# Key norms, gates and key-key products of a chunked delta rule, rearranged between VectorE, TensorE, ScalarE and GpSimd

## The diff under test

- The gates are projected first, by 8 matmuls of 32 columns, and the q, k, v projections have 384 columns. ScalarE copies the gates out, TensorE transposes them before the third projection, and VectorE computes all decays before it copies its two parts of q, k, v. Some constants move to the start of VectorE's queue, and the scaling of `w_out` moves behind the masks in GpSimd's.
- The norms of k and q are taken apart: VectorE sums and inverts those of k, TensorE sums the squares of q. The tables of Sigmoid and Sqrt are loaded at other places. `wz` gets its value part before k is scaled.
- The 7 columns of key-key products are packed behind one another (224 columns, 8 deep), with one operand read from a copy of k in PSUM for all but the first; TensorE sums them in two groups, of 2 and of 5 columns. VectorE scales the first group before the solve, and the second after its first column. Two matmuls that keep TensorE busy are added before these sums.
- GpSimd's order becomes `bdm`, the diagonal, key part of `wz`, `kd`, then `qn` and the 8 `amp` products; before, `qn` and two `amp` products came first.

```diff
--- before.py
+++ after.py
@@ -44,8 +44,9 @@
...
-    RHS_AT = 2
     DIAGONALS_AT = 5
+    KK_NEAR = 2
+    WARM_KK = 2
     FACTORS_AFTER = (0, 0, 1, 1, 2, 1, 1, 2)
...
@@ -213,9 +221,8 @@
             bdm = gb("bdm", [P, N, C, C])
...
-            lm = gb("lm", [P, N, C, C])
             am = gb("am", [P, N, C, C])
-            tmp = gb("tmp", [P, max(D, DH * N * (C - 1))])
+            tmp = gb("tmp", [P, D])
...
@@ -240,7 +247,15 @@
...
-            lm_psum = bank(5).rearrange("p (n i j) -> p n i j", n=N, j=C)
+            pairs_at = [N * sum(C - 1 - i for i in range(j)) for j in range(C)]
+            PAIRS, NEAR = pairs_at[C - 1], pairs_at[KK_NEAR]
+            kkp = tb1[:, TB - DH * PAIRS:TB].rearrange("p (d c) -> p d c", d=DH)
+            kn_psum = bank(0).rearrange("p (d n i) -> p d n i", d=DH, i=C)
+            def column(flat, j):
+                return flat[:, pairs_at[j]:pairs_at[j + 1]].rearrange("p (n i) -> p n i", n=N)
+            lm_psum = bank(5)[:, 256:256 + PAIRS]
...
@@ -584,9 +599,6 @@
             root(s_var, NT, mv[:, :, 1], 0, rstd[:, :], s_rstd)
-            pool.wait_ge(s_gates, 1)
-            pool.wait_ge(s_w, 16 * NWA)
-            link(pool.tensor_tensor(w_out_sb[:, :], w_out_sb[:, :], rows[:, 0, :], ALU.mult))
...
@@ -598,26 +610,28 @@
...
+            pool.wait_ge(s_gates, 1)
+            pool.wait_ge(s_w, 16 * NWA)
+            link(pool.tensor_tensor(w_out_sb[:, :], w_out_sb[:, :], rows[:, 0, :], ALU.mult))
             n3 = "p d (n i) -> p n i d"
             q4, k4 = (t[:, :, :].rearrange("p d (n i) -> p d n i", i=C) for t in (qn, kn))
+            pool.wait_ge(s_decay, 1)
+            pool.tensor_tensor(bdm[:, :, :, :], dm[:, :, :, :], gl[:, 1, :].rearrange("p (n i) -> p n i", i=C).unsqueeze(3).broadcast_to([P, N, C, C]), ALU.mult).then_inc(s_rhs, 1)
+            diagonal = gdiag[:, :, :, :].rearrange("p n k r -> p n (k r)")[:, :, DH:DH * R:R + 1]
+            pool.tensor_copy(diagonal, gm[:, :, C - 1:C].broadcast_to([P, N, DH])).then_inc(s_gdiag, 1)
+            pool.wait_ge(s_kn, 1)
+            pool.tensor_tensor(wz[:, :, :, DH:R], kn[:, :, :].rearrange(n3, i=C),
+                               bgm[:, :, :].unsqueeze(3).broadcast_to([P, N, C, DH]), ALU.mult).then_inc(s_rhs, 1)
+            pool.tensor_tensor(kd[:, :, :, :], kn[:, :, :].rearrange(n3, i=C),
+                               dm[:, :, C - 1, :].unsqueeze(3).broadcast_to([P, N, C, DH]), ALU.mult).then_inc(s_kd, 1)
             pool.wait_ge(s_qraw, 1)
             pool.wait_ge(s_rnorm, 1)
             link(pool.tensor_tensor(qn[:, :, :], q_raw[:, :, :], ss[:, 1, :].unsqueeze(1).broadcast_to([P, DH, L]), ALU.mult))
-            pool.wait_ge(s_kn, 1)
             for d in range(DH):
-                if d == RHS_AT:
-                    pool.wait_ge(s_decay, 1)
-                    pool.tensor_tensor(bdm[:, :, :, :], dm[:, :, :, :], gl[:, 1, :].rearrange("p (n i) -> p n i", i=C).unsqueeze(3).broadcast_to([P, N, C, C]), ALU.mult).then_inc(s_rhs, 1)
-                    pool.tensor_tensor(wz[:, :, :, DH:R], kn[:, :, :].rearrange(n3, i=C),
-                                       bgm[:, :, :].unsqueeze(3).broadcast_to([P, N, C, DH]), ALU.mult).then_inc(s_rhs, 1)
-                    pool.tensor_tensor(kd[:, :, :, :], kn[:, :, :].rearrange(n3, i=C),
-                                       dm[:, :, C - 1, :].unsqueeze(3).broadcast_to([P, N, C, DH]), ALU.mult).then_inc(s_kd, 1)
-                    diagonal = gdiag[:, :, :, :].rearrange("p n k r -> p n (k r)")[:, :, DH:DH * R:R + 1]
-                    pool.tensor_copy(diagonal, gm[:, :, C - 1:C].broadcast_to([P, N, DH])).then_inc(s_gdiag, 1)
                 pool.tensor_tensor(amp[:, d], q4[:, d].unsqueeze(3).broadcast_to([P, N, C, C]),
                                    k4[:, d].unsqueeze(2).broadcast_to([P, N, C, C]), ALU.mult).then_inc(s_amp, 1)
@@ -727,26 +741,29 @@
             act.wait_ge(s_cols, 1)
             act.wait_ge(s_xnT, 1)
             act.activation(hT[:, :], bank(2), ACT.Identity, scale=scale_shift[:, 1:2], bias=scale_shift[:, 0:1]).then_inc(s_hT, 1)
+            act.activation(pause[:, :], scale_shift[:, 0:1], ACT.Sigmoid)
+            act.wait_ge(s_gproj, 1)
+            act.activation(gates[:, :, :, :].rearrange("p s g h -> p g s h"),
+                           psum[0:L, NSEG - 1, 0:NSEG * 2 * H].rearrange("p (g s h) -> p g s h", g=NSEG, s=2), ACT.Copy).then_inc(s_graw, 1)
+            act.wait_ge(s_glanes, 1)
+            for i in range(2):
+                act.activation(gl[:, i, :], bank(6)[:, i * L:(i + 1) * L], ACT.Sigmoid, bias=bias_sb[:, i:i + 1]).then_inc(s_gates_out, 1)
             for g in (0, 2):
                 act.wait_ge(s_proj, g + 1)
-                src = psum[0:L, 2 * g:2 * g + 2, :]
                 act.activation(qkv[:, :, 2 * g:2 * g + 2, :].rearrange("p s g d -> p g s d"),
-                               src[:, :, 0:3 * D].rearrange("p g (s d) -> p g s d", s=3), ACT.Copy).then_inc(s_qkv_act, 1)
-                act.activation(gates[:, :, 2 * g:2 * g + 2, :].rearrange("p s g d -> p g s d"),
-                               src[:, :, 3 * D:3 * D + 2 * H].rearrange("p g (s d) -> p g s d", s=2), ACT.Copy).then_inc(s_qkv_act, 1)
-            act.activation(pause[:, :], scale_shift[:, 0:1], ACT.Sigmoid)
+                               psum[0:L, 2 * g:2 * g + 2, 0:3 * D].rearrange("p g (s d) -> p g s d", s=3), ACT.Copy).then_inc(s_qkv_act, 1)
+            act.activation(pause[:, :], eps_wide[:, 0, 0:1], ACT.Sqrt)
             for i in range(2):
                 act.wait_ge(s_lanes, i + 1)
                 act.activation(sq[:, i].rearrange("p d t -> p (d t)"), bank(i), ACT.Square).then_inc(s_sq, 1)
-            act.wait_ge(s_lanes, 3)
-            for i in range(2):
-                act.activation(gl[:, i, :], bank(2)[:, i * L:(i + 1) * L], ACT.Sigmoid, bias=bias_sb[:, i:i + 1]).then_inc(s_gates_out, 1)
             act.wait_ge(s_ss, 1)
-            act.activation(ss[:, :, :], ss[:, :, :], ACT.Sqrt).then_inc(s_norm, 1)
+            act.activation(ss[:, 0, :], ss[:, 0, :], ACT.Sqrt).then_inc(s_norm, 1)
             act.activation(q_raw[:, :, :].rearrange("p d t -> p (d t)"), bank(1), ACT.Copy).then_inc(s_qraw, 1)
+            act.wait_ge(s_kn, 1)
+            act.activation(bank(0), kn[:, :, :].rearrange("p d t -> p (d t)"), ACT.Copy).then_inc(s_knp, 1)
+            act.wait_ge(s_ss, 2)
+            act.activation(ss[:, 1, :], ss[:, 1, :], ACT.Sqrt).then_inc(s_norm, 1)
             act.wait_ge(s_vz, 1)
@@ -921,8 +938,16 @@
...
-            link(dve.memset(lm[:, :, :, :], 0.0))
+            dve.wait_ge(s_ident, 1)
+            link(dve.tensor_copy(ident_bf[:, :], ident[:, :]))
...
             dve.wait_ge(s_x, 16)
...
@@ -952,66 +977,59 @@
             link(dve.tensor_scalar(rows[:, 2, :], rows[:, 2, :], 1.0, None, ALU.add))
             dve.sem_inc(s_gates, 1)
-            dve.wait_ge(s_ident, 1)
-            link(dve.tensor_copy(ident_bf[:, :], ident[:, :]))
...
-            for g in (1, 3):
-                dve.wait_ge(s_proj, g + 1)
-                src = psum[0:L, 2 * g:2 * g + 2, :]
-                dve.tensor_copy(qkv[:, :, 2 * g:2 * g + 2, :].rearrange("p s g d -> p g s d"),
-                                src[:, :, 0:3 * D].rearrange("p g (s d) -> p g s d", s=3)).then_inc(s_qkv_dve, 1)
-                dve.tensor_copy(gates[:, :, 2 * g:2 * g + 2, :].rearrange("p s g d -> p g s d"),
-                                src[:, :, 3 * D:3 * D + 2 * H].rearrange("p g (s d) -> p g s d", s=2)).then_inc(s_qkv_dve, 1)
-            for i in range(2):
-                dve.wait_ge(s_sq, i + 1)
-                dve.tensor_reduce(ss[:, i, :], sq[:, i].rearrange("p d t -> p t d"), AX, ALU.add).then_inc(s_ssum, 1)
-            dve.wait_ge(s_ssum, 2)
-            link(dve.tensor_scalar(ss[:, :, :], ss[:, :, :], L2_EPS * L2_EPS, None, ALU.max))
-            dve.sem_inc(s_ss, 1)
             dve.wait_ge(s_gates_out, 2)
             a, bt = (gl[:, i, :].rearrange("p (n i) -> p n i", i=C) for i in range(2))
             flat = dm[:, :, :, :].rearrange("p n i j -> p n (i j)")
-            def decay(k):
+            for k in range(1, C):
                 link(dve.tensor_tensor(flat[:, :, k * C:C * C:C + 1], flat[:, :, (k - 1) * C:(C - 1) * C:C + 1], a[:, :, k:C], ALU.mult))
-            for k in range(1, C - 2):
-                decay(k)
-            dve.wait_ge(s_norm, 1)
-            link(dve.reciprocal(ss[:, :, :], ss[:, :, :]))
-            dve.sem_inc(s_rnorm, 1)
-            link(dve.tensor_tensor(kn[:, :, :], bank(0).rearrange("p (d t) -> p d t", d=DH), ss[:, 0, :].unsqueeze(1).broadcast_to([P, DH, L]), ALU.mult))
-            dve.sem_inc(s_kn, 1)
-            for k in range(C - 2, C):
-                decay(k)
             link(dve.tensor_tensor(gm[:, :, :], dm[:, :, :, 0], a[:, :, 0:1].broadcast_to([P, N, C]), ALU.mult))
             link(dve.scalar_tensor_tensor(bgm[:, :, :], gm[:, :, :], -1.0, bt, ALU.mult, ALU.mult))
```

(96 more changed lines are left out.)

## What the kernel has to compute

```
qkv = (x @ Wqkv.T).reshape(B, T, 3, H, DH)          # H = 16, DH = 8
q, k, v = _l2norm(qkv[:, :, 0]), _l2norm(qkv[:, :, 1]), qkv[:, :, 2]
alpha = jax.nn.sigmoid(x @ Wg.T + bg)
beta = jax.nn.sigmoid(x @ Wb.T + bb)
def step(S, inp):                                    # a scan over T = 512
    Sk = jnp.einsum('bhij,bhj->bhi', S, k_t)
    S = a * (S - b * Sk[..., :, None] * k_t[..., None, :]) + b * v_t[..., :, None] * k_t[..., None, :]
    o = jnp.einsum('bhij,bhj->bhi', S, q_t)
    return (S, o)
```

## Where the time went without the edit

| | value |
|---|---|
| time, median of 3 runs | 236.94 us |
| the profiled execution, its own time | 238.7 us |
| span of its cores | 229.9 to 237.0 us |
| mean granted TensorE clock of its cores | 0.892 to 0.931 |
| core shown (the slowest, core 3) | span 237.0 us, clock 0.892 |
| busy: TensorE, VectorE, ScalarE, GpSimd | 84%, 68%, 40%, 49% |
| chain that ended last: TensorE, VectorE, issue, ScalarE, DMA, GpSimd | 44%, 41%, 5%, 4%, 3%, 1% |

### One profiled run, no edit

How to read it: one execution, slowest core, us unless ns; L and a number is a source line. 1 busy time by engine, 2 the same in 40 slices (tenths; PEclk the granted TensorE clock), 3 DMA queues, 4 the chain that set the end, 5 groups by cost and what they waited for, 6 DMA issues and landing times.

```text
span 237.0 us, 3575 instructions; the slowest of 8 cores (229.9 to 237.0 us)
## 1 busy us (share of the span) xinstructions
PE 198.4 (84%) x1233; PEld 125.7 (53%) x1233; DVE 160.9 (68%) x357; ACT 94.9 (40%) x179; POOL 116.5 (49%) x202
## 2 busy tenths in 40 slices
PE   6597166999999886986887978898866999999994
PEld 6454112434579775852322333333422399999992
DVE  3274899999699965052677778778795156893870
ACT  2035401000020017224536878678765646333320
POOL 1223299697599994022016566566556337460000
PEclk9679655999999998578897999999995599999999
DMA  5300000000000000020480531011101240003301
GB/s 108 95 0 0 1 0 3 0 1 0 0 0 3 0 0 0 3 89 3 140 179 14 170 120 47 9 38 46 44 6 42 63 120 0 0 3 86 95 1 44
DMA packets 10994, 9.32 MB, mean 39 GB/s; under 512 B 1328, under 2 KB 9408, under 8 KB 10976
## 3 DMA queue, kind: packets, MB, share of 16 engines
q1 hardware_dynamic: 10688, 8.69, 13.6%
q10 hardware_dynamic: 288, 0.39, 0.7%
HBM read 7.82 MB, written 1.26 MB: 38 GB/s over the span
## 4 chain that ended last, share of the span: by engine, by line
PE 44%; DVE 41%; issue 5%; ACT 4%; DMA 3%; POOL 1%; DVEq 0%; ACTq 0%; POOLq 0%
DVE negm L1118 11%; PE psum L1589 5%; DVE sh L1040 4%; DVE sprod L1038 4%; PE psum L1343 3%; PE psum L1524 3%; PE psum L1484 3%; PE psum L1553 3%; DMA wmod_sb<-wmod 3%; PE psum L1555 3%; PE psum L1554 3%; PE psum L1303 3%; DVE tb L1021 2%; DVE lm L1012 2%; PE psum L1509 2%
## 5 line engine op out<-in xcount | busy, mean ns | idle before, releaser
L1118 DVE TENSOR_REDUCE negm<-psum 128x1 f32<-128x512 f32 x64 | 41.4, 686 | 12.3 <-PE psum L1484 10.4
L839 ACT ACTIVATE ex<-psum 128x1024 f32<-128x1024 f32 x32 | 32.4, 1022 | 9.1 <-PE psum L1509 9.0
L1553 PE MATMUL psum<-h_hi,w_hi 128*128 128x256 f32 x72 | 26.0, 361 | 0.0
L1221 DVE TENSOR_TENSOR hid<-psum,ex 128x256 f32<-128x256 f32 x36 | 14.6, 421 | 15.2 <-ACT ex L877 14.9
L1484 PE MATMUL psum<-ks,qs 64*128 64x512 bf16 x64 | 22.9, 396 | 1.4 <-DVE negm L1118 0.5
L1524 PE MATMUL psum<-ex,v_ext 128*32 128x256 f32 x256 | 23.0, 435 | 0.2
L877 ACT ACTIVATE ex<-psum 128x256 f32<-128x256 f32 x36 | 13.7, 383 | 21.3 <-PE psum L1555 21.3
L1589 PE MATMUL psum<-hid,w_down 128*128 128x256 f32 x72 | 20.3, 380 | 0.0
L1555 PE MATMUL psum<-h_lo,w_hi 128*128 128x256 f32 x72 | 20.3, 282 | 0.0
L1554 PE MATMUL psum<-h_hi,w_lo 128*128 128x256 f32 x72 | 20.3, 282 | 0.0
L1336 PE MATMUL psum<-amp,ident 128*128 128x512 f32 x16 | 11.5, 872 | 9.5 <-POOL amp L621 9.5
(11 more groups left out here) (248 smaller groups left out, 404.8 us busy)
## 6 DMA issues: line engine op xcount, KB each, us to landing
w_raw<-w_experts SPq DMA_DIRECT2D x9, 256.0 KB, 2.7
w_down<-w_experts SPq DMA_DIRECT2D x1, 1152.0 KB, 7.7
cb_first<-combine_rows SPq DMA_DIRECT2D x8, 128.0 KB, 3.2
ex<-combine_rows SPq DMA_DIRECT2D x8, 128.0 KB, 3.3
score_rows<-parts SPq DMA_DIRECT2D x2, 240.0 KB, 2.5
qs<-score_rows SPq DMA_DIRECT2D x2, 240.0 KB, 4.1
ks<-score_rows SPq DMA_DIRECT2D x2, 240.0 KB, 5.8
wmod_sb<-wmod ACTq DMA_DIRECT2D x1, 384.0 KB, 6.7
```

Source lines behind the costliest of these rows:

```text
L839: act.activation(ex[:, n % NX], psum[:, 3 + 2 * (n % 2):5 + 2 * (n % 2), :], ACT.Exp, scale=SCALE).then_inc(s_ex, 1)
L1118: dve.tensor_reduce(negm[:, w % 2, i // 2, i % 2:i % 2 + 1], ring_bank(u), AX, ALU.max, negate=True).then_inc(s_rel_dve, 1)
L1553: pe.matmul(dst, w_hi[:, e, columns], rhs_hi, start=start, stop=False, skip_group_check=True)
```

## A guess before measuring

The prediction took TensorE's queue to set the end of the stretch after VectorE's solve starts. Its terms, -2.0 - 1.1 - 0.7 + 1.0 = -2.8 us, gave 234.1 us, range 231.6 to 236.3.

## Timing with the edit

New time over old: 0.9892, so faster.

With the change the kernel takes 235.25 us (median of 14 runs, 233.63 to 245.53) against 238.07 us for the kernel before in the same series; the ratio is 0.9892 with a 95% interval of 0.9857 to 0.9927. In a second series it was 0.990 (0.9855 to 0.9944). So the change is worth about 2.5 us.

What follows compares the result with a forecast made beforehand.

Steps and rivals of the forecast that it cites:

- the step on what bounds the stretch: After the solve starts at 43 us, TensorE's queue sets the end, its `tb` sums running almost without a gap from 46.97 us.
- Ahead of the transposes: Before k's transposes: gate matmuls and two transposes add about 1.3 us, projections shrink, VectorE's decays delay; transposes about 1 us later.
- The start of the `tb` sums: Where the gain is read on TensorE: sooner by 2.0 us (k), 1.1 us (GpSimd) and 0.7 us (TensorE catching up).
- The first two terms: After the transposes: k ready about 2 us earlier; GpSimd from k to its last `amp` product 13.8 us against 14.9.
- The third term: TensorE's `amp` sums, before at half clock and ending 3.4 us behind GpSimd, should catch up 0.7 us sooner.
- Key-key sums on TensorE: About 5.5 us of key-key reductions leaving VectorE are worth little beyond what the `amp` sums gain.
- The way to the other side: Decays hold VectorE's copies by 2 us, all `amp` sums at half clock: about 237.5 us; chance of slower 0.07.

## Afterwards

### Why the prediction was right in its time and wrong in its bound

The prediction had 234.1 us from 236.94, a gain of 2.8 us; measured were 235.25 us from 238.07, also 2.8 us, and a ratio of 0.9892 (0.9857 to 0.9927). The sum came out by luck: the step on what bounds the stretch failed, and terms missed in ways that cancelled.

**The main cause of the gain.** Before, VectorE set when the first state of the scan was ready, 43.0 us after the transposes of k on every core: TensorE's last sums, those of the transfer terms (`tb`), waited for VectorE's products. The change makes VectorE's chain from there to its first `tb` product 8.5 us shorter (21.4 us before, 12.9 after), and TensorE's queue takes over as the bound, with the first state at 39.2 us. That is 3.85 us at a mark that lay between 42.96 and 43.04 us on the cores of before, and between 39.16 and 39.20 on 7 of 8 cores after. Not all of the 8.5 us is needed: with the key-key products and their reductions back on VectorE its chain is shorter by only 3.7 us, from the norms, the decays and the value part of `wz`, and the time is the same. Ahead of the transposes 1.9 us of the 3.85 are given back (5.86 + 7.91 us in the second profile of the changed kernel against 4.84 + 7.07; in the first profile, with four cores at half clock there, it is 3.6 us). The rest, about 2 us, is the gain; in the second series, averaged over cores and runs, the span fell by 2.4 us, from 233.6 to 231.2. No run shortens VectorE's chain alone.

**The step that failed: what set the end before.** The prediction took TensorE's queue of `amp` sums (query-key products) and `tb` sums for the bound, because the `tb` sums ran almost without a gap on core 3. That core and one other had the least waits of all: their `tb` sums began late (25.4 and 25.3 us after the transposes), on the other six at 24.7 to 25.0, and all eight had their first state at 43.0. A start that moves while the end stands is not on the path. The kernel before with TensorE kept busy by six added matmuls shows it: the `tb` sums start 1.0 us sooner at the median of the cores, the first state stays at 43.1 us on all of them, and the time is 0.9995 of before (0.9952 to 1.0038). The chain of waits of the kernel before says the same and could have been read ahead; on core 0 (start us, us, what) it runs over VectorE until the fourth `tb` column:

```profile
40.33 1.28 DVE tb L1021 x2
...
50.20 0.70 DVE tb L1021
50.95 1.98 PE psum L1343 x4
```

The chain of core 3 does the same: its fourth `tb` column is its last piece on VectorE, at 52.85 us.

**The start of the `tb` sums.** Predicted 3.8 us sooner after the transposes (2.0 by k, 1.1 by GpSimd, 0.7 by the clock), measured 2.4. The first two terms came out: k is scaled 1.96 us sooner, and GpSimd's last `amp` product ends 3.2 us sooner, against 3.1 predicted. The second did so by luck. The prediction gave GpSimd 13.8 us from k to that product; its own terms (1.7, 1.7, 1.3 and 8 times 1.17) add up to 14.1. Measured were 13.6 us, of other parts: the 8 products took 8.25 us in place of 9.4 and the three operations ahead of them 4.0 in place of 4.7, while 1.3 us went into a wait for the norm of q, for which the sum had nothing. The third term, 0.7 us sooner by the clock, came out 0.8 us later: TensorE now starts its `tb` sums 3.6 us behind GpSimd's last product, against 2.75 before, since the key-key sums hold its queue until 14 us after the transposes; the 8 `amp` sums and two decay diagonals, 8.6 us at full clock, then run back to back.

**The waits among the `tb` sums.** The prediction gave nothing for them. From the first `tb` sum to the first state it was 18.1 us before and is 16.6 us after, so 1.5 us came from products that now lie ready. With the 2.4 us above that makes 3.85 us, by chance what the prediction had from another split.

**Keeping TensorE at full clock.** This was carried with 0.7 us and is a condition of the whole gain. Without the two added matmuls the changed kernel takes 1.0089 of before (1.0061 to 1.0118): the granted clock is 0.53 in the key-key sums, these take 6.83 us in place of 4.15, and the first state comes 2.4 us later. That is about half of the 4.7 us lost; where in the later stages the rest goes stays open. The Trainium skill, "TensorE: Matmul & The Clock Gate", section "What's actually happening", says that the clock is gated between two levels by how busy the array has been recently; the trace agrees: 0.50 (that is 1.2 GHz) in the first 3.7 us of those key-key sums, behind 3.46 us of idle time, and 1.00 (2.4 GHz) in the changed kernel from 33.6 to 46.2 us, behind the two matmuls.

**Key-key sums on TensorE.** The prediction held the reductions that leave VectorE to be worth little; it put them at 5.5 us, and the seven take 4.4 us on core 3 of the kernel before. That stood: with the products and reductions back on VectorE the first state comes 0.3 us later and the ratio is 0.9906 (0.9863 to 0.9949), though VectorE starts its `tb` products 4.8 us later. The prediction's reason was wrong for the kernel before, and right for the changed one, where TensorE is the bound.

**Ahead of the transposes.** Predicted 1.0 us later. From the first projection matmul to the transposes it is 0.8 to 1.4 us on most cores (7.85 to 8.43 us against 7.07), and 2.9 to 4.0 us on 4 of 8 cores in one profile and on 2 of 8 in the other, where the clock stays at half speed through the gate matmuls and the first projections. One cost was missed: the projections start 1.0 to 1.2 us later after the silu, because GpSimd's memsets and copy now fall beside VectorE's normalisation of x. With GpSimd's scaling of `w_out` put back ahead of these memsets and this copy those 1.1 us came back, yet beside each other the two kernels took 235.67 and 235.52 us; what it costs at the end is not resolved.

**The way to the other side** was named as VectorE's copies held up by the decays and TensorE at half clock through all `amp` sums. The second happens as soon as the two added matmuls are taken out, in the key-key sums in place of the `amp` sums, and the time then does end above the kernel before, at 241.2 us against 238.6.

### What to carry to other kernels

Whether a queue is the bound is not seen from its own gaps on one core: compare cores on which its start differs, and see whether its end moves with it. When work is moved onto an engine that will become the bound, count what it holds up in that engine's queue, and see to it that TensorE comes to it out of busy time: two matmuls of no use, 3.3 us of otherwise idle time, were worth 2% here, half of it traced to this stretch. Take all cores of the trace, measured between marks on each of them, before sizing a term by one core.

### What the runs showed of the hardware

The same small operation of VectorE costs several times as much beside GpSimd. The lines below are VectorE's `gm` and `bgm` of the kernel before, beside GpSimd's first two `amp` products, and then of the changed kernel, with GpSimd idle:

```profile
29.58 2.13 POOL L621 TENSOR_TENSOR amp<-qn,kn 128x512 f32<-128x512 f32 x2
29.79 0.98 DVE L996 TENSOR_TENSOR gm<-dm,gl 128x64 f32<-128x64 f32 x1
30.80 0.99 DVE L997 SCALAR_TENSOR_TENSOR bgm<-gm,gl 128x64 f32<-128x64 f32 x1
```

```profile
20.39 0.27 DVE L985 TENSOR_TENSOR gm<-dm,gl 128x64 f32<-128x64 f32 x1
20.69 0.23 DVE L986 SCALAR_TENSOR_TENSOR bgm<-gm,gl 128x64 f32<-128x64 f32 x1
```

1.97 us became 0.50 us, for 64 elements a partition each. It looks like waiting for GpSimd's instruction to end, not like a slower stream: on core 4 of the changed kernel the last of the four `xn` (0.28 us each when alone) began with GpSimd's copy and ended 0.07 us behind it:

```profile
9.83 1.11 DVE L968 TENSOR_SCALAR xn<-x_tok,mv,rstd 128x128 f32<-128x128 f32 x1
```

```profile
9.83 1.04 POOL L611 COPY rep<-ident 128x1024 f32<-128x1024 f32 x1
```

The Trainium skill, "GPSIMD Engine Reference", section "Key points", says that GpSimd shares its SBUF interfaces with VectorE, with contention for operations in a 2-port mode or with two SBUF inputs; the trace agrees in that `xn`, with one tensor as input, and `gm`, with two, are both held; no run here shows in which mode `xn` ran.

It depends on what GpSimd does. Beside its memsets the seven decays, which have two SBUF inputs, took no longer (1.73 us in all, in the changed kernel with the scaling of `w_out` back ahead of the memsets; 1.72 us with GpSimd idle). Beside its copy one of them, in another run of that kernel, was held until 0.05 us behind the copy, and the seven took 2.52 us:

```profile
17.13 1.04 POOL L614 COPY rep<-ident 128x1024 f32<-128x1024 f32 x1
17.22 1.00 DVE L984 TENSOR_TENSOR dm<-dm,gl 128x24 f32<-128x24 f32 x1
```

The `xn` wait for a memset too, here on core 2 of the changed kernel:

```profile
8.64 0.90 POOL L609 MEMSET sprod<- 128x448 f32 x1
8.68 0.93 DVE L968 TENSOR_SCALAR xn<-x_tok,mv,rstd 128x128 f32<-128x128 f32 x1
```

The clock of TensorE in the first 20 us differs between cores that run the same program: 1.00, 0.91, 0.83 or 0.74 of full speed on average in the first profile of the changed kernel, and the four cores with 0.74 lost 2.7 us or more from the first projection matmul to the transposes, against the 7.85 us of the fastest.
